# Neighbour sums of a graph kernel: each edge tile gathered once into a ring of 128 slots, selectors and register loads one group ahead, indices loaded by ScalarE

### What does this kernel compute?

```python
h = jnp.maximum(_layernorm(x, axis=-1), 0.0)
neigh_sum = jax.ops.segment_sum(h[edge_src], edge_dst, num_segments=n)
deg = jax.ops.segment_sum(jnp.ones((edge_dst.shape[0],)), edge_dst, num_segments=n)
neigh_mean = neigh_sum / jnp.maximum(deg, 1.0)[:, None]
out = x + jax.nn.relu((h + neigh_mean) @ W + b)
```

### Which lines change?

`plan_steps` now also writes a table of source indices by tile (`tile_tab`), made by 13 transposes on TensorE, and two more rows for each step: the ring slot of its tile (tile number modulo 128, times the row width) and the tile number plus one. `neighbour_sums` gathers the tiles of 98 batches, 1568 with padding, once each into a ring of 128 slots. TensorE reads slot and tile number into registers and waits until so many tiles have landed; ScalarE counts the landed ones in order and loads the index tables. VectorE makes the selectors of a group before the adds of the group before it.

```diff
@@ -51,6 +51,9 @@
 PAD_DST = BLOCKS * P
 AW = D + 1
 NEG = -1.0e30
+RING = 128
+TILE_BATCHES = -(-EDGE_TILES // BATCH)
+SPREAD = BLOCKS - 1
 EPS = 1e-5
@@ -190,12 +193,16 @@
         nxt = K.sb("nxt", [NBATCH, 3, BATCH])
         flags = K.sb("flags", [NBATCH, 4, BATCH])
         ag = K.sb("ag", [NBATCH, 2, BATCH])
-        blk_i = K.sb("blk_i", [NBATCH, 2, BATCH], I32)
+        blk_i = K.sb("blk_i", [NBATCH, 4, BATCH], I32)
...
+        ring_i = K.sb("ring_i", [NBATCH, 2, BATCH], I32)
+        tile_f = K.sb("tile_f", [P, CHUNKS, P])
+        tile_col = K.sb("tile_col", [P, 2, P], I32)
...
+        tile_ps = [K.ps(f"tile_ps{i}", [P, P]) for i in range(2)]
...
@@ -259,6 +270,12 @@
             sp.wait_ge(loaded, 16 * 3 * len(fields))
             sp.dma_start(C.edge_tab.rearrange("(c p) w -> p c w", p=P),
                          edges[:, :, :, :].rearrange("p c f e -> p c (f e)")).then_inc(stored, 16)
+
+            tile_cols = C.tile_tab.rearrange("(c b) p j -> c p b j", b=P // BATCH)
+            for c in range(CHUNKS):
+                sp.wait_ge(tile_copied, c + 1)
+                sp.dma_start(tile_cols[c], tile_col[:, c % 2, :].rearrange("p (b j) -> p b j", j=BATCH)
+                             ).then_inc(tile_stored[c % 2], 16)
...
             for n in range(2):
                 sp.wait_ge(cols_stored[n], 16 * 5 * ((CHUNKS + 1 - n) // 2))
+                sp.wait_ge(tile_stored[n], 16 * ((CHUNKS + 1 - n) // 2))
         @block.tensor
         def _(pe):
             pe.wait_ge(summed, 1)
             pe.matmul(count_ps[:, :], C.ones[:, :], below[:, :, :].rearrange("p f b -> p (f b)"),
                       start=True, stop=True).then_inc(turned, 1)
+            pe.wait_ge(tiles_cast, 1)
+            for c in range(CHUNKS):
+                if c >= 2:
+                    pe.wait_ge(tile_copied, c - 1)
+                pe.transpose(tile_ps[c % 2][:, :], tile_f[:, c, :], C.ident[:, :]).then_inc(tile_turned, 1)
             pe.wait_ge(facts_ready, 2)
             pe.transpose(facts_ps[:, :], facts[:, :, :].rearrange("p f c -> p (f c)"), C.ident[:, :]
                          ).then_inc(facts_turned, 1)
@@ -380,6 +403,12 @@
             done(dve.tensor_tensor(facts[:, 0, :], facts[:, 0, :], step_f[:, :], ALU.add))
             done(dve.tensor_scalar(facts[:, 0, :], facts[:, 0, :], float(EDGE_TILES - 1), None, ALU.min))
             dve.tensor_copy(tile_i[:, :], facts[:, 0, :]).then_inc(facts_ready, 1)
+            dve.tensor_copy(tile_f[:, :, :], edges[:, :, 0, :]).then_inc(tiles_cast, 1)
+            for c in range(CHUNKS):
+                dve.wait_ge(tile_turned, c + 1)
+                if c >= 2:
+                    dve.wait_ge(tile_stored[c % 2], 16 * (c // 2))
+                dve.tensor_copy(tile_col[:, c % 2, :], tile_ps[c % 2][:, :]).then_inc(tile_copied, 1)
             dve.wait_ge(gathered, 16 * CHUNKS)
             dve.tensor_copy(src_f[:, :, :], steps[:, :, 0, :])
             done(dve.tensor_copy(dst_g[:, :, :], steps[:, :, 1, :]))
@@ -417,6 +446,10 @@
             same, goes, one = flags[:, 0, :], flags[:, 1, :], flags[:, 2, :]
             dve.tensor_scalar(blk_i[:, 0, :], now[:, 3, :], float(3 * D), None, ALU.mult)
             dve.tensor_scalar(blk_i[:, 1, :], now[:, 3, :], float(AW), None, ALU.mult)
+            dve.tensor_scalar(blk_i[:, 3, :], now[:, 0, :], 1.0, None, ALU.add)
+            done(dve.tensor_copy(ring_i[:, 0, :], now[:, 0, :]))
+            done(dve.tensor_scalar(ring_i[:, 1, :], ring_i[:, 0, :], RING - 1, None, ALU.bitwise_and))
+            dve.tensor_scalar(blk_i[:, 2, :], ring_i[:, 1, :], float(AW), None, ALU.mult)
             dve.tensor_tensor(same, now[:, 0, :], nxt[:, 0, :], ALU.is_equal)
             dve.tensor_tensor(goes, now[:, 2, :], nxt[:, 1, :], ALU.is_equal)
             dve.tensor_tensor(one, now[:, 1, :], now[:, 2, :], ALU.is_equal)
@@ -1254,31 +1287,43 @@
                 act.activation(a, a, ACT.Relu).then_inc(clipped, 1)
 
 
+def fetch_values(engine, tab, at, least, most):
+
+    _, vals = engine.bass.values_load_multi_w_load_instructions(
+        tab[0:1, at:at + GROUP], engines=[engine.engine], min_val=least, max_val=most,
+        skip_runtime_bounds_check_because="plan_steps makes them from tile numbers below EDGE_TILES")
+    return vals
+
+
 def neighbour_sums(nc, C):
+
+
 
     with ExitStack() as st:
         K = Kit(nc, st, "s_")
-        depth = 2
         index = K.sb("index", [P, 2, BATCH], I32)
-        blk = K.sb("blk", [1, 2, BATCH], I32)
+        blk = K.sb("blk", [1, 2, 3, BATCH], I32)
         dstc = K.sb("dstc", [P, 2, BATCH])
-        got = K.sb("got", [P, GPB, GROUP, AW])
+        got = K.sb("got", [P, RING, AW])
         sel = K.sb("sel", [P, 2, GROUP, P])
         sum_ps = [K.ps(f"sum_ps{i}", [P, 2, 2 * P]) for i in range(2)]
+        index_in = [K.sem(f"index_in{i}") for i in range(2)]
         tabs_in = [K.sem(f"tabs_in{i}") for i in range(2)]
         got_in = [K.gather_sem(C.root, f"got_in{i}") for i in range(BATCH)]
         cleared = K.sem("cleared")
         passed = K.sem("passed")
+        landed = K.sem("landed")
         sel_ready = K.sem("sel_ready")
         pair_summed = K.sem("pair_summed")
         step_added = K.sem("step_added")
         block = K.block()
         acc = C.acc[:, :, :].rearrange("p b w -> p (b w)")
-
-        def batches(engine, emit):
+        ring = got[:, :, :].rearrange("p r w -> p (r w)")
+
+        def batches(engine, count, emit):
             for par in range(2):
                 emit(0, par)
-            with engine.Fori(1, NBATCH // 2) as pair:
+            with engine.Fori(1, count // 2) as pair:
                 for par in range(2):
                     emit(pair * 2, par)
 
@@ -1287,29 +1332,56 @@
             def emit(k0, par):
                 k = k0 + par
                 waits(sp, step_added, k * BATCH - BATCH)
-                sp.dma_start(index[:, par, :], C.index_tab[bass.ds(k, 1), :, :]
-                             .rearrange("b p j -> (b p) j")).then_inc(tabs_in[par], 16)
                 sp.dma_start(dstc[:, par, :], C.dst_tab[bass.ds(k, 1), :, :]
                              .rearrange("b p j -> (b p) j")).then_inc(tabs_in[par], 16)
-                sp.dma_start(blk[0:1, par, :], C.block_tab[bass.ds(k, 1), 1, :]).then_inc(tabs_in[par], 16)
-            batches(sp, emit)
+                sp.dma_start(blk[0:1, par, :, :], C.block_tab[bass.ds(k, 1), 1:4, :]).then_inc(tabs_in[par], 16)
+            batches(sp, NBATCH, emit)
 
         @block.gpsimd
         def _(pool):
-            pool.memset(got[:, :, :, D], 1.0).then_inc(cleared, 1)
-
-            def emit(k0, par):
-                k = k0 + par
-                pool.wait_ge(tabs_in[par], k0 * 24 + 48)
+            pool.memset(got[:, :, D], 1.0).then_inc(cleared, 1)
+
+            def emit(k, i):
+                pool.wait_ge(index_in[i % 2], (k - i % 2) * 8 + 16)
                 for g in range(GPB):
-
-                    wait_alone(pool, pair_summed, k * (BATCH // 2) + (g * GROUP - BATCH + GROUP) // 2, passed)
+                    waits(pool, landed, k * BATCH + (g * GROUP + GROUP - BATCH))
+
+                    wait_alone(pool, pair_summed, k * (BATCH // 2) + (g * GROUP + GROUP + SPREAD + 1 - RING) // 2, passed)
                     for j in range(GROUP):
                         n = g * GROUP + j
                         pool.indirect_dma_start(
-                            got[:, g, j, 0:D], None, C.h_tab,
-                            bass.IndirectOffsetOnAxis(ap=index[:, par, n:n + 1], axis=0)).then_inc(got_in[n], 16)
-            batches(pool, emit)
+                            got[:, i * BATCH + n, 0:D], None, C.h_tab,
+                            bass.IndirectOffsetOnAxis(ap=index[:, i % 2, n:n + 1], axis=0)).then_inc(got_in[n], 16)
+            turn = RING // BATCH
+            for i in range(turn):
+                emit(i, i)
+            with pool.Fori(1, TILE_BATCHES // turn) as lap:
+                for i in range(turn):
+                    emit(lap * turn + i, i)
+            for k in range(TILE_BATCHES // turn * turn, TILE_BATCHES):
+                emit(k, k % turn)
+
+        @block.scalar
+        def _(act):
+            def load_index(k, par):
+                act.dma_start(index[:, par, :], C.tile_tab[bass.ds(k, 1), :, :]
+                              .rearrange("b p j -> (b p) j")).then_inc(index_in[par], 16)
+
+            def emit(k0, par, more):
+                k = k0 + par
+                for n in range(BATCH):
+
+                    act.wait_ge(got_in[n], k * 16 + 16)
+                    act.sem_inc(landed, 1)
+                if more:
+                    load_index(k + 2, par)
+            for par in range(2):
+                load_index(par, par)
+            with act.Fori(0, TILE_BATCHES // 2 - 1) as pair:
+                for par in range(2):
+                    emit(pair * 2, par, True)
+            for par in range(2):
+                emit(TILE_BATCHES - 2, par, False)
 
```

(52 more changed lines are left out.)

### What did one profiled run look like?

How to read it: one execution, slowest core, us unless ns; L and a number is a source line. 1 busy time by engine, 2 the same in 40 slices (tenths; PEclk the granted TensorE clock), 3 DMA queues, 4 the chain that set the end, 5 groups by cost and what they waited for, 6 DMA issues and landing times. The chain is left out here.

```text
span 7604.8 us, 193645 instructions
## 1 busy us (share of the span) xinstructions
PE 5816.0 (76%) x46725; PEld 4891.0 (64%) x46725; DVE 4953.3 (65%) x19172; ACT 3888.9 (51%) x16071; POOL 4756.8 (63%) x5032
## 2 busy tenths in 40 slices
PE   1589999999999958999999999991455555555554
PEld 0278888888888827888888888881333333333332
DVE  3877878777877777787878787776333333333334
ACT  0368888888888835888888888883000000000002
POOL 0077676666676606777667677660677777777771
PEclk9999999999999979999999999995555555555556
DMA  5354444444444435444444444443211111111113
GB/s 127 97 156 150 146 146 149 149 147 145 149 149 148 131 114 155 150 147 146 149 149 148 145 150 149 148 146 102 78 53 53 53 53 53 53 53 53 53 53 110
DMA packets 650004, 895.06 MB, mean 118 GB/s; under 512 B 319407, under 2 KB 448343, under 8 KB 649943
## 3 DMA queue, kind: packets, MB, share of 16 engines
q0 software_dynamic: 214032, 548.99, 24.2%
q1 hardware_dynamic: 435911, 345.37, 15.4%
HBM read 824.77 MB, written 68.91 MB: 118 GB/s over the span
## 5 line engine op out<-in xcount | busy, mean ns | idle before, releaser
L930 POOL DMA_INDIRECT a_got<-source_tab,a_index x3328 | 3159.3, 949 | 1333.6 <-issue 947.6
L968 PE MATMUL a_z_ps<-rel_tabs,a_hot 128*128 128x256 bf16 x16640 | 2372.6, 273 | 58.5 <-DVE a_hot L1082 41.0
L1327 PE MATMUL s_sum_ps<-s_got,s_sel 128*128 128x129 f32 x3328 | 1148.8, 478 | 1117.6 <-DVE s_sel L1343 911.9
L1309 POOL DMA_INDIRECT s_got<-h_tab,s_index x1664 | 1579.2, 949 | 509.1 <-issue 495.6
L1327 PEld LDWEIGHTS s_sum_ps<-s_got,s_sel 128*128 128x128 f32 x3328 | 800.3, 318 | 1466.2 <-DVE acc L1353 705.5
L968 PEld LDWEIGHTS a_z_ps<-rel_tabs,a_hot 128*128 128x128 bf16 x16640 | 1457.4, 98 | 244.3 <-issue 70.1
L1353 DVE TENSOR_TENSOR acc<-acc,s_sum_ps 128x129 f32 x1664 | 482.3, 290 | 1324.4 <-PE s_sum_ps L1327 1205.4
L1102 DVE SCALAR_TENSOR_TENSOR acc<-acc,a_shrink,a_sum_ps 128x129 f32 x3328 | 1148.2, 345 | 182.8 <-PE a_sum_ps L951 22.5
L1110 DVE SCALAR_TENSOR_TENSOR a_unread<-a_z_ps,a_bend 128x128 bf16<-128x128 f32 x3328 | 813.4, 284 | 578.8 <-PE a_z_ps L977 574.6
L1057 ACT ACTIVATE a_unread<-a_z_ps 128x128 bf16<-128x128 f32 x3328 | 871.1, 267 | 581.5 <-PE a_z_ps L977 551.7
L1419 ACT ACTIVATE f_x_now<-acc 128x128 f32<-128x128 f32 x1 | 0.3, 309 | 2178.1 <-DVE acc L1444 2178.1
(11 more groups left out here) (195 smaller groups left out, 4244.3 us busy)
## 6 DMA issues: line engine op xcount, KB each, us to landing
a_row_sb<-row_tab SPq DMA_DIRECT2D x418, 512.0 KB
a_got<-source_tab,a_index POOLq DMA_INDIRECT x3328
s_got<-h_tab,s_index POOLq DMA_INDIRECT x1664, 2.5
source_tab<-n_out SPq DMA_DIRECT2D x196, 128.0 KB, 1.7
own_tab<-n_out SPq DMA_DIRECT2D x196, 64.0 KB, 1.5
m_own<-own_tab SPq DMA_DIRECT2D x28, 448.0 KB, 3.6
a_gate<-gate_tab SPq DMA_DIRECT2D x416, 8.0 KB
skip_tab<-l_other SPq DMA_DIRECT2D x1, 6272.0 KB, 23.6
```

The lines of the kernel that those rows point to most:

```text
L930: pool.indirect_dma_start(got[:, g, j, :, :].rearrange("p f d -> p (f d)"), None, C.source_tab, bass.IndirectOffsetOnAxis(ap=index[:, par, ...
L968: pe.matmul(z_ps[g % 2][:, j, :], hot[:, g // 2, pack, g % 2 * GROUP + j, :], C.rel_tabs[:, n, :, :].rearrange("p f d -> p (f d)"), start= ...
L1309: pool.indirect_dma_start(got[:, g, j, 0:D], None, C.h_tab, bass.IndirectOffsetOnAxis(ap=index[:, par, n:n + 1], axis=0)).then_inc(got_in[ ...
L1327: mm = pe.matmul(sum_ps[j // 2][:, j % 2, 0:AW], sel[:, g % 2, j, :], got[:, g, j, :], start=True, stop=True)
```

### What were the times without the change?

| | us |
|---|---|
| median of 3 runs (lowest, highest) | 7613.03 (7611.99, 7614.89) |
| the profiled execution's own time | 7606.68 |
| its span in the trace | 7604.8 |
| neighbour sums, start of the first gather to end of the last add | 5354.8 to 7444.5 |
| PE, DVE, POOL busy in 5440 to 7510 of the span | 1111.5, 737.0, 1514.4 |
| granted TensorE clock there | 0.50 |

### What was expected?

The prediction took GpSimd's gathers to bound the neighbour sums, not TensorE. From 7613 us it took 120 for fewer gathers and 10 for waiting, added 9 for planning and 1 for the stage's end: 7493 us, range 7478 to 7520.

### Faster or slower?

Change in run time: -0.48%.

The changed kernel takes 7575.49 us (median of 5 runs, 7575.33 to 7577.99) against 7613.03 us (5 runs): a ratio of 0.9952, interval [0.9937, 0.9966]. It is faster by 37.5 us, where 120 had been forecast.

What follows compares the result with a forecast made beforehand.

Steps and rivals of the forecast that it cites:

- What bounds the stage: Neighbour sums: GpSimd's gathers set the time, not TensorE; one gather costs 1.247 us, 1664 of them make 2075 us.
- 96 gathers fewer are worth 120 us: Neighbour sums: gathering each edge tile once leaves 1568 gathers, 96 fewer at 1.247 us each, 120 us off GpSimd.
- What is moved lies off this path: Neighbour sums: earlier selectors and semaphore relays on ScalarE lie off GpSimd's path; no time was put on them.
- 10 us of waiting for TensorE removed: Neighbour sums: the ring's slack should remove GpSimd's waiting for TensorE, 10 us off.
- Others can follow: Neighbour sums: TensorE and VectorE keep pace; TensorE's matmuls with five new register loads take about 3.9 us a group.
- The way that the prediction feared most: Neighbour sums: TensorE's register loads in series make a group 5.1 us, the kernel about 7663 us; chance of slower 0.04.
- The end of the stage: End of neighbour sums: TensorE waits for four gathers at once through ScalarE, adding about 1 us.
- The planning: Planning: a cast and 13 turned tiles cost 5 to 15 us beyond VectorE's idle time, taken as 9.

### Why was the prediction right in its direction and wrong in its size?

**The main cause.** The change moved VectorE's selectors (the instructions that compare a row of numbers with the destinations of four steps) onto the starts of GpSimd's gathers, and a gather that starts while VectorE compares two tiles in SBUF, the on-chip memory of the kernel's tiles, waits for the end of that instruction. The gathers went from 949 to 996 ns, 74 us over 1568 of them, on the engine that sets the stage's time. With the selector's constant input read from PSUM (the memory of TensorE's products) instead of SBUF, and nothing else changed but the one copy that puts it there, the gathers took 943 ns and the kernel 7495.5 us instead of 7575.5. The reverse shows the same: a second selector, whose result nobody reads, behind each selector of the kernel before took that kernel from 7612.9 to 7724.7 us with two SBUF inputs and left it at 7609.1 with one of them in PSUM (one execution each).

The Trainium skill, in "SBUF — State Buffer", section "Who interferes with whom", says that a VectorE instruction with two SBUF inputs contends with a GpSimd instruction that reads SBUF, and that one with at most one SBUF input, outside the two-port modes, does not. The traces agree: 1.196 us mean for the gathers that start in a selector with two SBUF inputs, 0.943 us when it has one. The same section tells of a probe in which a `tensor_tensor` did not stall a DMA issued by GpSimd; the gathers here, which read their row numbers from an SBUF tile, were held by one for up to about 0.52 us (the longest took 1.463 us against 0.944), and for them the measurement decides.

**What bounds the stage: right.** It was said that GpSimd's gathers set the stage's time and TensorE does not. After the change GpSimd's gap between gathers is 0.305 us as before, and TensorE waits 1139.9 us for landed tiles.

**96 gathers fewer are worth 120 us: right, while a gather costs the same.** With the selector's input in PSUM the time from the first gather's start to the last one's end fell from 2086.1 to 1956.9 us, by 129.2: 120 for the 96 gathers, and 9 for the few collisions that the kernel before already had and that also went (949 to 943 ns, 1568 times).

**"What is moved lies off this path": wrong, and this is the step that failed.** The prediction held that earlier selectors and ScalarE's counting could not touch GpSimd's gathers. It was read from waits and semaphores alone: the selectors had slack on VectorE, so their place seemed free. But their place in time is not free for GpSimd. In the kernel before, 361 of the 416 selectors started 0.3 to 0.56 us into a gather and were over before the next began, and only 51 of 1629 gathers started in one; after, 93 of 416 selectors are over before the next gather, and 322 of 1545 gathers start in one. Which part of the change moved them is shown only in part: with the selectors put back into their own group the gathers took 979 ns, so 17 of the 47 ns came with their order. The other 30 came with the ring, the wait of TensorE for whole groups of landed tiles, its register loads or ScalarE's counting. The wait for whole groups seems the likeliest, as it sets when the adds before a selector can start, but no run here takes these apart. The cost, 74 us, was no term of the sum, and the range of 7478 to 7520 us had no room for it.

**10 us of waiting for TensorE removed: wrong.** They are the usual 0.30 us gaps, put down to TensorE where its semaphore happened to be the last to come: before, the 34 gaps put down to it were 0.305 us each, as long as the 1594 that no wait explains, and after the change the gap per gather stayed at 0.305 us. The sum had left them out of the price of a gather (1.247 us, truly 1.254) and then counted them as a gain.

**Others can follow: right.** TensorE and VectorE kept pace with gathers at 943 ns in the run with the PSUM input, with five register loads a group on TensorE, which there still waited 1058.4 us for landed tiles. The way that the prediction feared most, a group of 5.1 us through those loads, did not come: 416 groups in the 1958.1 us from first gather to last add are 4.71 us each. (By its own terms that way gave about 7660 us, and not the 7663 that stand there.)

**The end of the stage: right. The planning: mis-sized.** Forecast was 1 us more for the end; from the last gather to the next stage's first instruction it was 0.8. Forecast were 9 us more for the planning's new table; the neighbour sums began 15.5 us later. The stores of the table, two in flight, held VectorE 6.0 us longer, inside the 5 to 15 that was estimated. The rest stood in no term. The batch norm instructions of the first layer norm took 30.5 us (178.8 to 209.3) instead of 27.2 (171.7 to 198.9), in idle time that no wait explains, and those of the layer norm right before the neighbour sums took 46.0 us from first to last start instead of 43.1. Why is open, as for the remaining 3 us. In the run with the input in PSUM the stage began 12.0 us later than before, not 15.5, so a few us of this move from one execution to the next.

**How near the number was without the failed step, and why.** With the input in PSUM the kernel took 7495.5 us, close to the forecast 7493. That is in part luck: the 10 us of TensorE's waiting that the sum took off did not exist, but the 9 us of collisions of the kernel before, which the sum did not know of, went in their place.

**The selectors one group ahead brought no gain.** With that part undone and the ring kept, the kernel took 7548.3 us, 27 us less than with both. TensorE then waited 168.0 us for selectors instead of 3.7, but it is not the engine that sets the stage's time. Whether the earlier order gains anything once the selector's input is in PSUM was not run.

### What carries over to other kernels?

When GpSimd issues gathers back to back and is the bottleneck, ask of every VectorE instruction near it how many inputs it takes from SBUF, and when it starts: its slack on VectorE does not make it free. A constant operand moved to PSUM costs one copy and room in PSUM, and took the collisions away (80 us here). The runs show this for f32 `tensor_tensor` alone. In a trace, a group whose mean rose by some per cent is best split by what else was running at its instructions' starts, before a wait or an address is blamed.

### What did the runs show of the hardware that had not been expected?

- An indirect DMA issue of GpSimd that starts inside a VectorE `tensor_tensor` with two SBUF inputs takes about 0.1 us longer for each 0.1 us of that instruction still to come: 1.122, 1.219, 1.323 and 1.402 us with 0.3, 0.4, 0.5 and 0.6 us left, against 0.944 us. It ends 0.81 to 0.83 us after the VectorE instruction.
- In the changed kernel 12 gathers started within 0.045 us after a selector's start. They kept their 0.94 us, and it was the selector that was longer, 0.72 to 0.77 us instead of 0.69.
- VectorE's adds of a PSUM tile to an SBUF tile, 1664 in the stage, lengthened no gather: in the run with the selector's input in PSUM, 353 of 1542 gathers started in one and had a mean of 944 ns, the others 943.
- Where the profile puts 0.30 us of idle time of GpSimd down to a semaphore between two gathers, it may be the gap that is always there: in the changed kernel the 142 gaps put down to TensorE or ScalarE and the 1402 put down to nothing were all 0.305 us on average.
